# Chunk 1 scaled straight from PSUM, other banks and orders in the prologue, and chunks 2 and 3 modulated on VectorE

## The diff under test

In the prologue, scale and shift for chunk 1's norm are read from PSUM, where they were first copied to SBUF by ScalarE. Chunk 1's k and q are no longer copied to SBUF by ScalarE: VectorE multiplies them with their factor from PSUM. The banks of the sums of squares and of the second modulation rows change, the waits with them. The large `wmod` transfer is issued ahead of `tok[:, 1]`. Three warm-up matmuls go from after the modulation rows to before the first scale matmul. The high part of the third q/k/v weight goes from ScalarE to VectorE, and several operations change places in the orders of TensorE, ScalarE and VectorE. For chunks 2 and 3, VectorE normalises and modulates in eight two-operation instructions; before, it normalised in four and GpSimd multiplied and added two wide rows. The statistics of the second norm go one tile later, those of chunk 2 five tiles earlier.

```diff
-        scale_bank, shift_bank, rows_bank = tr_ps[0], tr_ps[1], [out_ps[0], up_ps[1]]
+        scale_bank, shift_bank, rows_bank = tr_ps[0], tr_ps[1], [out_ps[0], up_ps[0]]
-        k_sum_bank, q_sum_bank = [tr_ps[1], tr_ps[0]], [tr_ps[0], tr_ps[1]]
+        k_sum_bank, q_sum_bank = [gate_ps[1], gate_ps[1]], [gate_ps[0], up_ps[1]]
...
+            sp.dma_start(wmod[:, :, 2 * D:6 * D], wmod_d[:, :, 2 * D:6 * D]).then_inc(wmod_in[2], 16)
             sp.dma_start(tok[:, 1], tok_v[:, 1]).then_inc(tok_in[1], 16)
-            sp.dma_start(wmod[:, :, 2 * D:6 * D], wmod_d[:, :, 2 * D:6 * D]).then_inc(wmod_in[2], 16)
...
+                for _ in range(3):
+                    nc.tensor.matmul(up_ps[1][:, 0:D], ones[:, :], unit[:, :], start=True, stop=True)
...
             keep_awake(5)
             modulation_rows(0)
-            keep_awake(3)
...
             for f in range(KD):
                 project("q", 0, f, q_bank[0][f]).then_inc(q_ps_ok[f], 1)
+            pe.wait_ge(k_ln_ok, 1)
             project("v", 0, 1, v_bank[0][1]).then_inc(v_ps_ok[1], 1)
+            first_transposes(1)
+            pe.wait_ge(wv_ok[0], 1)
             sum_squares("q", 0)
-            first_transposes(1)
+
+            pe.wait_ge(h_ok, h_ok_at(1))
+            pe.wait_ge(mod_copied, 2)
             for f in range(KD):
-                pe.wait_ge(q_ln_ok if f == 0 else k_ln_ok, 1)
-                project("k", 1, f, k_bank[1][f]).then_inc(k_ps_ok[f], 1)
+                project_high("k", 1, f, k_bank[1][f])
+            for f in range(KD):
+                project_low("k", 1, f, k_bank[1][f]).then_inc(k_ps_ok[f], 1)
...
                 bank = (k_bank if what == "k" else q_bank)[c]
-                if c == 1:
-                    nc.scalar.activation(normal(what, 1)[:, f, :], bank[f][:, :], ACT.Copy)
                 nc.scalar.activation(squares(what, c)[:, f, :], bank[f][:, :], ACT.Square).then_inc(...)
...
             def modulated_norm(c):
-                scale, shift = ((scale_bank[:, 0:D], shift_bank[:, 0:D]), (mod_scale[:, :], mod_shift[:, :]))[c]
+                scale, shift = scale_bank[:, 0:D], shift_bank[:, 0:D]
...
-                normalise(h_tok, tok[:, c], mean_var, rstd, rstd_ok, c + 1, norm_ok)
+                for t in range(TT):
+                    later(nc.vector.scalar_tensor_tensor(out=h_tok[:, t, :], in0=tok[:, c, t, :], scalar=mean_var[:, t, 0:1],
+                                                         in1=mod_scale[:, :], op0=ALU.subtract, op1=ALU.mult))
+                dve.wait_ge(rstd_ok, c + 1)
+                settle()
+                for t in range(TT):
+                    last = nc.vector.scalar_tensor_tensor(out=h_tok[:, t, :], in0=h_tok[:, t, :], scalar=rstd[:, t:t + 1],
+                                                          in1=mod_shift[:, :], op0=ALU.mult, op1=ALU.add)
+                last.then_inc(h_ok, 1)
...
-                src = k_bank[0][f][:, :] if c == 0 else k[:, f, :]
+                src = k_bank[c][f][:, :] if c < 2 else k[:, f, :]
-                src = q_bank[0][f][:, :] if c == 0 else q[:, f, :]
+                src = q_bank[c][f][:, :] if c < 2 else q[:, f, :]
...
+            dve.wait_ge(wqkv_in[1], 16)
+            nc.vector.tensor_scalar(wqkv_hi[:, 1], wqkv_raw[:, 1], 1.0, 0.0, ALU.mult, ALU.add).then_inc(wqkv_hi_ok[1], 1)
             modulated_norm(1)
...
+            h_low(1, 0)
+            h_low(1, 1)
             scale_q(0, 0)
             scale_q(0, 1)
-            h_low(1, 0)
-            h_low(1, 1)
...
-                if j == J - 1 and b + 1 in PROJECT_IN:
+                if j == (2 if b == 0 else J - 1) and b + 1 in PROJECT_IN:
                     ln1_stats(PROJECT_IN[b + 1])
-                        ln1_normalise(c)
+                        ln1_modulate(c)
                 if j == 1:
                     take_rows(b - 1)
+                if j == 2 and BLOCKS[b - 1][0] == MIX:
+                    ln2_stats(b - 1)
...
-            def modulate(c):
-                pool.wait_ge(norm_ok, c - 1)
-                wide = mod_scale[:, :].unsqueeze(1).to_broadcast([P, TT, D])
-                link(nc.gpsimd.tensor_tensor(h_tok[:, :, :], h_tok[:, :, :], wide, ALU.mult))
-                wide = mod_shift[:, :].unsqueeze(1).to_broadcast([P, TT, D])
-                nc.gpsimd.tensor_tensor(h_tok[:, :, :], h_tok[:, :, :], wide, ALU.add).then_inc(h_ok, 1)
```

More of the change, by code:

```diff
@@ L204, in adaln_kernel @@
         dve_step, pool_step, act_step = sem("dve_step"), sem("pool_step"), sem("act_step")
-        wqkv_hi_ok, wqkv_lo_ok = sem("wqkv_hi_ok"), sem("wqkv_lo_ok")
+        wqkv_hi_ok, wqkv_lo_ok = [sem(f"wqkv_hi_ok{part}") for part in range(3)], sem("wqkv_lo_ok")
         w_hi_ok = [sem(f"w_hi_ok{layer}") for layer in (MIX, FFN)]
         w_lo_ok = [[sem(f"w_lo_ok{layer}_{j}") for j in range(J)] for layer in (MIX, FFN)]
-        stats_ok, rstd_ok, norm_ok = sem("stats_ok"), sem("rstd_ok"), sem("norm_ok")
+        stats_ok, rstd_ok = sem("stats_ok"), sem("rstd_ok")
         h_ok, h_sum_ok, h_rms_ok, hs_ok = sem("h_ok"), sem("h_sum_ok"), sem("h_rms_ok"), sem("hs_ok")
@@ L312, in keep_awake @@
             def keep_awake(n):
-                pe.wait_ge(wqkv_hi_ok, 1)
+                pe.wait_ge(wqkv_hi_ok[0], 1)
                 for _ in range(n):
@@ L343, in transit_x, with project_high @@
                 transit_transpose("x", c, x2_tok)
-            def project(what, c, f, bank):
-                part = PARTS.index(what)
-                hi, lo = (h1_hi, h1_lo) if c == 1 else (h_hi, h_lo)
+            def project_high(what, c, f, bank):
+                part, hi = PARTS.index(what), h1_hi if c == 1 else h_hi
                 cols_f = slice(f * P, (f + 1) * P)
-                first = what == "k" and f == 0
                 if c == 0 and f == 0:
@@ L353, in project @@
                 for k in range(KD):
-                    if first:
+                    if what == "k" and f == 0:
                         pe.wait_ge(h_hi_ok, KD * c + k + 1)
@@ L357, in project, with project_low @@
                     nc.tensor.matmul(bank[:, :], wqkv_lo[:, part, k, cols_f], hi[:, k, :], start=False, stop=False)
+            def project_low(what, c, f, bank):
+                part, lo = PARTS.index(what), h1_lo if c == 1 else h_lo
                 for k in range(KD):
-                    if first and c < 2:
+                    if what == "k" and f == 0 and c < 2:
                         pe.wait_ge(h_lo_ok, KD * c + k + 1)
-                    elif first:
+                    elif what == "k" and f == 0:
                         pe.wait_ge(tr_free[k], turn("h", c) + 1)
-                    last = nc.tensor.matmul(bank[:, :], wqkv_hi[:, part, k, cols_f], lo[:, k, :], start=False, stop=k == KD - 1)
+                    last = nc.tensor.matmul(bank[:, :], wqkv_hi[:, part, k, f * P:(f + 1) * P], lo[:, k, :], start=False, stop=k == KD - 1)
                 return last
+            def project(what, c, f, bank):
+                project_high(what, c, f, bank)
+                return project_low(what, c, f, bank)
             def transit_project(what, c):
@@ L395, in hidden_tile @@
                 for which, bank, taken, full in ((1, gate_ps[t % 2], silu_ok, gate_full), (0, up_ps[t % 2], hid_lo_ok, up_full)):
-                    if t == 1 and which == 0:
+                    if t == 0 and which == 0:
                         pe.wait_ge(rows_copied, 2)
                         pe.wait_ge(gate_copied, 2)
+                    if t == 1:
+                        pe.wait_ge(k_ln_ok if which == 1 else q_ln_ok, 2)
                     if t >= 2:
@@ L404, in hidden_tile @@
                         pe.wait_ge(wv_ok[t], 1)
+                        pe.wait_ge(q_ln_ok, 1)
                     for k in range(KD):
@@ L423, in down_tile @@
                     for f in range(KD):
-                        pe.wait_ge(q_sq_ok[f], 2)
+                        pe.wait_ge(qn_ok[f], 2)
                 elif j == 0:
@@ L447, in _ @@
                 project("k", 0, f, k_bank[0][f]).then_inc(k_ps_ok[f], 1)
-            pe.wait_ge(mod_copied, 2)
             sum_squares("k", 0)
-            for f in range(KD):
-                pe.wait_ge(h_lo_ok, f + 1)
             project("v", 0, 0, v_bank[0][0]).then_inc(v_ps_ok[0], 1)
+            pe.wait_ge(gate_copied, 1)
             pe.wait_ge(rows_copied, 1)
@@ L466, in _ @@
             modulation_rows(1)
+            pe.wait_ge(wv_ok[1], 1)
             sum_squares("k", 1)
@@ L475, in _ @@
                 if t == 1:
-                    pe.wait_ge(q_ln_ok, 2)
-                    pe.wait_ge(k_ln_ok, 2)
+                    for f in range(KD):
+                        pe.wait_ge(kn_ok[f], 2)
                     transit_project("v", 1)
@@ L615, in wqkv_high @@
                 act.wait_ge(wqkv_in[part], 16)
-                nc.scalar.activation(wqkv_hi[:, part], wqkv_raw[:, part], ACT.Copy).then_inc(wqkv_hi_ok, 1)
```

(61 more changed lines are left out.)

## The computation

```python
mod = (_silu(L0_c) @ L0_wmod).reshape(L0_c.shape[0], 6, 1, -1)
sa, ca, ga, sb, cb, gb = (mod[:, i] for i in range(6))
ga = (2 * (ga >= 0) - 1) * jnp.maximum(jnp.abs(ga), 0.25)      # gb likewise
h = _layernorm(x, axis=-1) * (1 + ca) + sa
# attn: q, k, v = split(_rms(h) @ w_qkv.T); q = _rms(q); k = _rms(k); w = exp(k)
#       y = sigmoid(q) * cumsum(w * v) / (cumsum(w) + 1e-06)
#       u, g = split(y @ w_swiglu.T);  attn = h + u * silu(g) @ w_out.T
x = x + ga * attn(h)
h = _layernorm(x, axis=-1) * (1 + cb) + sb
x = x + gb * ((silu(h @ w_gate.T) * (h @ w_up.T)) @ w_down.T)
```

## Baseline

| | before |
|---|---|
| median of 3 runs | 354.62 us |
| profiled execution, its own time | 353.82 us |
| its span | 352.0 us |
| TensorE busy | 332.4 us (94%) |
| VectorE busy | 238.7 us (68%) |
| ScalarE busy | 184.5 us (52%) |
| GpSimd busy | 84.4 us (24%) |
| chain that ended last | TensorE 60%, VectorE 27%, issue 6% |

### One profiled run, no edit

One profiled execution on the slowest core, in us unless ns is written; L12 is line 12 of the kernel. 1 busy time (PEld: TensorE's weight loads), 2 busy tenths in 40 slices (PEclk: granted clock), 3 DMA queues, 4 the chain that ended last, 5 costly groups with the idle time before them and its releaser, 6 DMA issues.

```text
span 352.0 us, 4899 instructions
## 1 busy us (share of the span) xinstructions
PE 332.4 (94%) x1794; PEld 279.5 (79%) x1794; DVE 238.7 (68%) x409; ACT 184.5 (52%) x341; POOL 84.4 (24%) x79
## 2 busy tenths in 40 slices
PE   5896998999799999999899999999999999999994
PEld 3563576887688888888788888887888888888884
DVE  4699699899978828999753427997643365255334
ACT  4589988643555775583633455584432223343220
POOL 1122068601799720051680000041000000000000
PEclk9999999999999999999999999999999999999999
DMA  8994000000000000000010000000010000001001
GB/s 262 396 427 141 0 0 0 2 0 2 1 0 3 0 2 0 0 3 1 0 61 0 3 0 0 2 1 2 0 60 2 0 0 2 1 2 61 2 0 60
DMA packets 7304, 13.16 MB, mean 37 GB/s; under 512 B 1136, under 2 KB 5744, under 8 KB 6768
## 3 DMA queue, kind: packets, MB, share of 16 engines
q1 hardware_dynamic: 6864, 12.59, 9.7%
q10 hardware_dynamic: 416, 0.26, 0.2%
HBM read 10.75 MB, written 2.10 MB: 36 GB/s over the span
## 4 chain that ended last, share of the span: by engine, by line
PE 60%; DVE 27%; issue 6%; ACT 2%; DMA 2%; SPq 1%; DVEq 0%; POOL 0%
PE out_ps L433 6%; PE out_ps L435 6%; PE out_ps L434 6%; PE up_ps L408 6%; PE up_ps L409 6%; PE up_ps L413 6%; PE gate_ps L409 5%; PE gate_ps L408 5%; PE gate_ps L413 5%; DVE up_ps L964 3%; DMA wmod<-wmod 2%; DVE k_fm L869 2%; DVE hid_lo L971 2%; DVE tok L942 2%; DVE out_fm L938 2%
## 5 line engine op out<-in xcount | busy, mean ns | idle before, releaser
L964 DVE TENSOR_TENSOR up_ps<-up_ps,sil 128x512 f32<-128x512 f32 x64 | 44.4, 694 | 49.0 <-PE up_ps L413 48.2
L628 ACT ACTIVATE hid_hi<-up_ps 128x512 fp32r<-128x512 f32 x64 | 38.3, 599 | 71.2 <-DVE up_ps L964 71.1
L971 DVE TENSOR_TENSOR hid_lo<-up_ps,hid_hi 128x512 fp32r<-128x512 f32 x64 | 43.9, 685 | 35.2 <-ACT hid_hi L628 27.9
L622 ACT ACTIVATE sil<-gate_ps 128x512 f32<-128x512 f32 x64 | 38.3, 599 | 45.3 <-PE gate_ps L413 45.1
L433 PE MATMUL out_ps<-mix_down_hi,hid_hi 128*128 128x256 f32 x128 | 36.1, 282 | 1.0 <-DVE out_fm L938 1.0
L435 PE MATMUL out_ps<-mix_down_hi,hid_lo 128*128 128x256 f32 x128 | 36.2, 283 | 0.0
L435 PE MATMUL out_ps<-ffn_down_hi,hid_lo 128*128 128x256 f32 x128 | 36.2, 283 | 0.0
L434 PE MATMUL out_ps<-ffn_down_lo,hid_hi 128*128 128x256 f32 x128 | 36.2, 283 | 0.0
L434 PE MATMUL out_ps<-mix_down_lo,hid_hi 128*128 128x256 f32 x128 | 36.2, 283 | 0.0
L433 PE MATMUL out_ps<-ffn_down_hi,hid_hi 128*128 128x256 f32 x128 | 36.1, 282 | 0.0
L408 PE MATMUL up_ps<-y_hi,mix_up_hi 128*128 128x512 f32 x64 | 25.5, 399 | 4.7 <-DVE hid_lo L971 4.5
(11 more groups left out here) (215 smaller groups left out, 775.0 us busy)
## 6 DMA issues: line engine op xcount, KB each, us to landing
ffn_up_raw<-wffn_up SPq DMA_DIRECT2D x2, 1024.0 KB, 16.8
out<-tok SPq DMA_DIRECT2D x8, 256.0 KB, 2.3
tok<-x SPq DMA_DIRECT2D x3, 512.0 KB, 20.8
mix_up_raw<-wmix_up SPq DMA_DIRECT2D x1, 1536.0 KB, 12.3
wmod<-wmod SPq DMA_DIRECT2D x1, 1024.0 KB, 8.5
ffn_down_raw<-wffn_down SPq DMA_DIRECT2D x1, 1024.0 KB, 19.9
wqkv_raw<-wqkv SPq DMA_DIRECT2D x3, 256.0 KB, 8.5
mix_down_raw<-wmix_out SPq DMA_DIRECT2D x1, 768.0 KB, 13.8
```

The source lines that it names most:

```text
L622: nc.scalar.activation(sil[:, t % 2, :], gate_ps[t % 2][:, :], ACT.Silu).then_inc(silu_ok, 1)
L628: nc.scalar.activation(hid_hi[:, t % HS_SLOTS, :], up_ps[t % 2][:, :], ACT.Copy).then_inc(hid_hi_ok, 1)
L964: nc.vector.tensor_tensor(up_ps[t % 2][:, :], up_ps[t % 2][:, :], sil[:, t % 2, :], ALU.mult).then_inc(hid_ok, 1)
L971: nc.vector.tensor_tensor(hid_lo[:, s, :], up_ps[t % 2][:, :], hid_hi[:, s, :].bitcast(f32), ALU.subtract).then_inc(hid_lo_ok, 1)
```

## Measured

Run time went down by 3.3%.

The changed kernel takes 342.43 us (median of 4 runs, 341.93 to 342.91), the kernel before 354.28 us beside it (4 runs, 353.37 to 354.76). The ratio is 0.9668, with a 95% interval of 0.9642 to 0.9694: 11.9 us faster. The prediction said 347.1 us with a range of 344.5 to 351.5 us, so the direction was right, the size too small, and the measured time lies outside the range.

What follows compares the result with a forecast made beforehand. TensorE is nearly never idle from about 55 us on, so only the prologue and a few block waits can give time. 5.5 + 1.5 + 0.5 = 7.5 us gave 347.1 us, range 344.5 to 351.5 us.

Steps and rivals of the forecast that it cites:

- The bound: Whole kernel: TensorE nearly never idle from about 55 us on, so time comes only from the prologue and few block waits.
- The start: Prologue: with `wmod` ahead of the tokens and the warm-ups behind the modulation rows gone, first transposes start about 1.5 us sooner.
- Reading from PSUM: Prologue, chunk 1: shift pass from PSUM takes about 2 us off VectorE's chain; scaling q falls from 2.92 to 1.3 us.
- The prologue as a sum: Prologue up to the third hidden tile, at 54.97 us before: that tile was put 5.5 us sooner.
- The blocks: Waits of TensorE in the blocks: 1.5 us from the 2.2 us wait plus 0.5 us net from the others.
- the 2.2 us wait: Block 1: most of this TensorE wait should go, as GpSimd is quiet and the second norm's statistics leave; 1.5 us.
- perhaps 0.5 us net: Other block waits: gain limited since VectorE has little slack in block 0 and TensorE now runs ahead of it.
- The reason given for block 1: Block 1: quiet GpSimd cuts adding the rows from 3.50 to 1.3 us; statistics leaving offset about 2 us of new instructions.
- The way to the other side: New bank-sharing waits eat the prologue's gain; modulation delays hidden tiles of blocks 1 and 3 by 2 us each; near 357 us.

## Afterwards

### Why the prediction was right in its direction and too small

The gain of 11.9 us is TensorE's idle time, taken out at two kinds of places. In the prologue 7.0 us: with the old order of the transfers and the old place of the warm-ups put back alone, all later tiles came 2.0 us later; with chunk 1's norm reading SBUF copies again, 1.6 us; with chunk 1's k and q scaled from SBUF copies again, 2.1 us; the remaining 1.3 us were not run by themselves. In the blocks 4.6 us: with the modulation put back on GpSimd alone, 3.5 us of them stayed, which are the moved statistics', and 1.1 us went. With only the prologue changed the kernel took 347.96 us, with only the blocks changed 350.33 us, beside 354.16 us before; in the traces the two parts, 7.1 and 4.6 us, add up to the whole. The medians give 10.0 of the 11.9 us; each of these two kernels had, in its trace, a stretch at a lower granted clock, which cost it 1.4 and 1.3 us.

- The bound was right. The forecast said that time can come only from the prologue and from the few waits of the blocks, because TensorE is nearly never idle else. All but 0.2 us of the gain lies there.
- The start: forecast 1.5 us, measured 2.0 us. The large transfer of `wmod` now takes 6.8 us from issue to landing instead of 8.5, and the modulation rows begin at 9.92 instead of 12.03 us, though they still wait 0.93 us for it. The warm-ups between rows and transposes are gone, and the transposes then wait for ScalarE instead, 0.60 us.
- Reading from PSUM: right. The shift pass of chunk 1 took 3.68 us from SBUF and 1.65 us from PSUM; with only the SBUF copies put back it took 3.54 us while GpSimd was splitting weights. One instruction of it and the GpSimd instruction beside it, from the two timelines of the kernel before:

```profile
19.05 1.46 DVE L794 SCALAR_TENSOR_TENSOR h_tok<-h_tok,rstd,mod_shift 128x256 f32<-128x256 f32 x1
18.95 1.27 POOL L1188 TENSOR_TENSOR wqkv_lo<-wqkv_raw,wqkv_hi 128x512 fp32r<-128x512 f32 x1 [8.95 <-ACT wqkv_hi L616]
```

The next pair is alike (1.50 us beside 1.31 us). Both VectorE instructions end 0.3 us behind GpSimd's, as if each had waited for all of it; undisturbed, one takes about 0.47 us. The Trainium skill, page "SBUF — State Buffer", section "SBUF: two separate sides", says that a VectorE operation with two SBUF inputs and a GpSimd operation that reads SBUF exclude each other for the whole instruction. The trace agrees, with the 0.3 us above, and with one of the two inputs in PSUM the pass took 1.9 us less.

- The prologue as a sum: forecast 5.5 us at the third hidden tile, measured 6.97 us. The projection of chunk 1 was put 3 to 4 us sooner and came 5.06 us sooner; from there to the third hidden tile the forecast had about 2.0 us, and 1.9 us were measured. So what was too small lies ahead of the projection: the start by half a microsecond, and the rest up to it, put at 1.5 to 2.5 us and measured at 3.0. The forecast gave no price to the transposes of chunk 1 going ahead of the sum of q's squares, which lets ScalarE make the high part while TensorE sums; the wait of 1.54 us there is gone. That last link is read from the trace only.
- The blocks: this is the step that failed. The forecast took 1.5 us from the 2.2 us wait and "perhaps 0.5 us net" from all the others, "since VectorE has little slack in block 0 and TensorE now runs ahead of it". That made 2.0 us; 4.6 us were measured, 2.3 us at the 2.2 us wait and 2.3 us elsewhere. All three waits of blocks 1 and 3 went, 0.81, 2.18 and 0.96 us in the kernel before, and TensorE running 7 us ahead created none: with only the blocks changed the same 4.6 us were gained as in the full change. The list of waits that the forecast went by ended at 120 us, so the one of block 3, worth 1.2 us, was not in it.
- The reason given for block 1 named two causes, GpSimd's wide addition and the statistics. The addition did slow the adding of the rows there (3.50 against 1.28 us), but with the modulation put back on GpSimd it was slow again (2.94 us) and no wait came back in that block: moving the 1.8 us of statistics from just ahead of the hidden tile's low part was enough. Whether a quiet GpSimd would have been enough without that was not run. The slow operation that mattered was in block 3, where splitting `x` took 2.51 us against 1.30, and TensorE waited 0.96 us for the output banks.
- The way to the other side (new waits from shared banks and from the longer modulation, 2 us each) did not appear: VectorE's eight instructions took 3.3 us in block 1, where four took 1.4, and TensorE had no wait in that block.

The range failed because both terms were short together: 2.6 us in the blocks and 1.5 us in the prologue. With 7.0 us for the prologue and the 2.0 us forecast for the blocks, the sum would have been 345.6 us, inside the range; with 5.5 and 4.6 us it would have been 344.5 us, its low end. The waits that could be seen in the kernel before add up to 0.81 + 2.18 + 0.96 = 3.95 us in blocks 1 and 3, which is most of the 4.6 us measured there; behind each of the hidden tiles' waits the first matmul also took 0.50 us, where it takes 0.39 or 0.40 us in nearly all tiles without one.

### What to carry to other kernels

When one engine works through a fixed order and is full, list its waits one by one and ask of each what VectorE did just before the releasing instruction. Work that nobody needs yet, ahead of an instruction that releases a bank, can cost most of its length: here 1.8 us of statistics stood in two such places, and moving both gave back 3.5 us without a new wait. List the waits over the whole execution: the one left off the list here was worth 1.2 us. A slow operation only matters if one behind it is waited for: take both together, not the slow one alone. And where VectorE works beside GpSimd, reading one input straight from PSUM kept it at its own speed here (1.65 us instead of 3.54, 1.29 instead of 2.53) and saves the copy as well.

### What the runs showed of the hardware

The matmuls of 256 columns at the start took 634 ns in the kernel before. After three more warm-up matmuls the same ones took, in the changed kernel and in the one with k and q copied to SBUF, by the lines of the scale matmuls:

```profile
L300 PE MATMUL tr_ps<-wmod,silu_c_wide x4: 379/416/763, 5.2 to 6.3; 128*128 128x256 f32 x4
```

```profile
L300 PE MATMUL tr_ps<-wmod,silu_c_wide x4: 634/634/767, 5.2 to 6.7; 128*128 128x256 f32 x4
```

(shortest, median and longest in ns; the first line is the changed kernel's, the second that of the kernel with k and q copied). Both have the same warm-ups and nothing different before them. So the same warm-ups brought the fast matmuls in one execution and not in the other; VectorE's first norm began at 6.84 and at 7.45 us (7.44 us before). Of the five profiled executions with these warm-ups four had matmuls of 379 ns there, and their first transposes began between 12.12 and 12.50 us, the fifth's at 13.11 us. The granted clock is recorded as 1.00 over these matmuls in all of them, so it is the lengths that show it. Thus about 0.6 us of the 2.0 us gained at the start is not certain in every execution.

Idle time can also cost more than itself. With only the prologue changed, around the wait of 2.05 us in block 1, which ended at 89.90 us, the granted clock was 0.81, by the view of busy time by stage (length, busy us of each engine, granted clock, DMA):

```profile
86.00:95.00 9.00, 6.95 (x34) 5.90 (x34) 5.70 (x13) 3.62 (x13) 6.82 (x10) 0.81 0.00 0
91.00:92.00 1.00, 1.00 (x4) 0.71 (x3) 0.69 (x1) 1.00 (x4) 0.92 (x3) 0.50 0.00 0
```

It fell to 0.50, the lower of its two levels, 1 us behind the end of the wait, and stayed there until 94 us. The matmuls of 256 columns took 410 ns in that time instead of 280, and the tiles behind lost 1.4 us against the kernel before, which had a wait of 2.18 us at the same place and a clock of 1.00. With only the blocks changed the stretch from 30 to 40 us had a clock of 0.83, with 0.50 from 33 to 36 us, behind a wait of 1.54 us; the third hidden tile, for which this kernel was 0.5 us ahead of the kernel before at chunk 1's projection, came 0.8 us after it, so 1.3 us were lost. The kernel before has the same wait of 1.54 us and kept a clock of 1.00. What decides whether the clock falls is not settled by these runs.
